# Layer-norm statistics in a fused attention and feed-forward kernel: x's on ScalarE before the batches, the next stage's after them, and the ranked exponentials with a bias

**Profiler page.** The page is one execution under the profiler, slowest core; times in us unless marked ns, Lnnn a source line. Parts: engine busy times, 40 slices in busy tenths (PEclk is TensorE's granted clock), DMA queues, the critical chain, the costliest instruction groups (busy, mean ns, idle before and its releaser), DMA issues. The chain is left out here.

```text
span 1503.4 us, 24492 instructions
## 1 busy us (share of the span) xinstructions
PE 1203.0 (80%) x7028; PEld 869.8 (58%) x7032; DVE 887.9 (59%) x2553; ACT 580.3 (39%) x1116; POOL 466.2 (31%) x749
## 2 busy tenths in 40 slices
PE   2597999999857756584958793868999989999997
PEld 1395677777646545373746672655666645555554
DVE  8998999999234643452625363565766634453534
ACT  2324566665322113252635331634666641212110
POOL 2237344555450336326141704622221000000000
PEclk9858999999979978697978896876999999999999
DMA  9000000000007412383823731625100000000000
GB/s 267 0 2 1 1 1 1 1 1 1 1 8 192 143 43 80 107 252 97 262 80 91 259 101 56 96 70 136 16 13 10 2 1 1 14 0 14 0 14 15
DMA packets 92463, 91.98 MB, mean 61 GB/s; under 512 B 27057, under 2 KB 77747, under 8 KB 92341
## 3 DMA queue, kind: packets, MB, share of 16 engines
q1 hardware_dynamic: 80052, 65.32, 14.5%
q0 software_dynamic: 12288, 25.18, 6.8%
HBM read 75.79 MB, written 14.68 MB: 60 GB/s over the span
## 5 line engine op out<-in xcount | busy, mean ns | idle before, releaser
L2263 PE MATMUL gq_psH<-gq_xT,gq_w 128*128 (+1 forms) x564 | 102.9, 309 | 53.3 <-ACT gq_act L1981 28.4
L2263 PEld LDWEIGHTS gq_psH<-gq_xT,gq_w 128*128 128x128 f32 x564 | 83.4, 209 | 81.6 <-issue 76.6
L3503 ACT ACTIVATE m_silu<-m_psG 128x512 f32<-128x512 f32 x48 | 28.7, 597 | 215.3 <-PE m_psU L3623 215.3
L2273 PE MATMUL gq_psY<-leaf_w,gq_hT 128*128 (+1 forms) x282 | 95.2, 422 | 20.0 <-issue 14.3
L3556 DVE TENSOR_TENSOR m_act<-m_silu,m_psU 128x512 f32<-128x512 f32 x48 | 33.0, 687 | 122.5 <-ACT m_silu L3503 107.7
L1865 POOL DMA_INDIRECT gq_x<-rows_x,gq_token_i x48 | 47.0, 979 | 174.0 <-PE gq_psX L2252 105.6
L3623 PE MATMUL m_psG<-m_xnT,m_gate 128*128 128x512 f32 x192 | 91.2, 597 | 2.1 <-PEq L192 2.1
L3623 PE MATMUL m_psU<-m_xnT,m_up 128*128 128x512 f32 x192 | 91.4, 599 | 0.0
L2149 DVE SCALAR_TENSOR_TENSOR gq_hT<-gq_xT,unit_leaf,gq_act 128x128 f32<-128x128 f32 x141 | 49.6, 352 | 61.7 <-issue 28.6
L1981 ACT ACTIVATE gq_act<-gq_psH,leaf_b 128x128 f32<-128x128 f32 x141 | 51.4, 365 | 75.4 <-remote 41.5
L783 DVE MATCH_REPLACE8 s_product_a_rest<-a_top,s_product_a_rest 128x256 f32<-128x256 f32 x192 | 76.1, 408 | 0.3 <-issue 0.3
(11 more groups left out here) (574 smaller groups left out, 3063.6 us busy)
## 6 DMA issues: line engine op xcount, KB each, us to landing
leaf_w<-in_group_w SPq DMA_DIRECT2D x128, 128.0 KB
leaf_w<-in_group_w SPq DMA_DIRECT2D x64, 256.0 KB
a_w<-in_L_xattn_W SPq DMA_DIRECT2D x2, 1024.0 KB, 11.9
rows_x<-token_rows SPq DMA_DIRECT2D x8, 256.0 KB, 5.4
sorted_y_q<-gq_y SPq DMA_DIRECT2D x16, 128.0 KB, 3.9
sorted_y_k<-rows_ahead SPq DMA_DIRECT2D x16, 128.0 KB, 4.4
sorted_y_v<-gq_y SPq DMA_DIRECT2D x16, 128.0 KB, 1.7
rows_f<-token_rows SPq DMA_DIRECT2D x8, 256.0 KB
```

The source lines that it names most:

```text
L2263: last = pe.matmul(psH[n % 2][:, 0:P], w1[n % 3][:, c, :], xT[:, c, bass.ds(g * -P + u * P, P)], start=(c == 0), stop=(c == DC - 1))
L2273: pe.matmul(psY[n % 3][:, 0:D], hT[n % 2][:], weights.w2[:, bass.ds(g * D, D)], start=True, stop=True).then_inc(y_ps, 1)
```

**Starting point.**

- time, median of 3 runs: 1381.75 us (1381.48 to 1383.94)
- span of the profiled execution: 1503.4 us
- VectorE (DVE) busy, 0 to 87 us: 77.48 us
- VectorE busy, 87 to 448 us: 287.33 us
- TensorE (PE) busy, 87 to 448 us: 315.49 us
- ScalarE (ACT) busy, 87 to 448 us: 180.65 us
- GpSimd (POOL) busy, 87 to 448 us: 188.95 us
- VectorE and TensorE busy, 200 to 240 us: 38.20 us and 38.23 us
- TensorE's granted clock, 87 to 125 us and 160 to 390 us: 0.58 and 1.00 of full
- VectorE's pair sum of a batch (L808), first and eighth: 117.4 and 378.4 us

**Computes.**

```python
# stage 1: x = x + xattn(layernorm(x), ctx, ...); per batch of 256 tokens
x_text = layernorm(x)                                     # mean and variance of x
Q, K, V = x_text @ Wq, ctx @ Wk, ctx @ Wv                 # 4 heads of 32
scores = einsum('bthd,bghd->bhtg', Q, K) / sqrt(32)
topv, topi = lax.top_k(scores, 32)
probs = softmax(topv, axis=-1)                            # scattered back, mean over the heads
c_t = einsum('btg,bgd->btd', attn_mean, V)
u = layernorm(x_text, g_norm_in, b_norm_in)               # a second factor from the same statistics
scale_in, shift_in = split(c_t @ W_film_in + b_film_in, 2)
y = s4d(u * (1 + mod_gate * scale_in) + mod_gate * shift_in)   # long convolution by rfft, irfft
scale_out, shift_out = split(c_t @ W_film_out + b_film_out, 2)
xt = x_text + y * (1 + mod_gate * scale_out) + mod_gate * shift_out
xt = xt + gelu(layernorm(xt, g_ffn, b_ffn) @ W1 + b1) @ W2 + b2
x = x + layernorm(xt, g_norm_out, b_norm_out)
# stage 2: x = x + ffn(layernorm(x), ...), which begins with the statistics of x and
xn = (h - mean(h)) / sqrt(std(h, ddof=1) + 1e-5)          # h = layernorm(x)
# then tree-routed leaves for q, k, v, attention and a routed feed-forward;
# stage 3: cross-attention of 16 heads; stage 4: a mixture of 8 experts
```

**Modification.** Three things are changed in the first stage. The statistics of x are no longer taken by VectorE: ScalarE sums each tile (Copy with an accumulated output), GpSimd turns the sums into negative means, ScalarE sums the squares about them, and GpSimd makes the factors; this is done in three groups (batch 0, batch 1, batches 2 to 7), all ahead of step 0. The second stage's statistics of batches 0 to 4 are taken together in step 7 and those of batches 5 and 6 in step 9, with GpSimd's factors in the same two groups. And VectorE's subtraction before the exponentials is gone: ScalarE takes eight exponentials of 128x32, one for each row group, with the largest as bias.

```diff
-    reached_apart(pool, x_var, f)          # factors of batch f, from bn_aggr
+    pool.wait_ge(x_squared, group + 1)     # factors of a group
+    pool.wait_ge(x_centred, group + 1)
+    do(pool.tensor_scalar(x_var1[:, q], x_var1[:, q], 1.0 / D, None, ALU.mult))
...
-                    if ST <= i + 3 < B:
-                        factors(i + 3)
-                    if 0 <= i - 4 < NEXT - 2:
-                        next_factors(i - 4)
...
+                    if m == B - 1:
+                        next_factors(0, NEXT - 2)
...
+                def sums(group):
+                    q = tiles_of(group)
+                    for t in range(q.start, q.stop):
+                        alone(act.activation(unread[:], core.x[:, t, :], ACT.Copy,
+                                             accum_out=x_sum[:, t:t + 1]))
+                    act.activation(unread[:, 0:1], unread[:, 0:1], ACT.Copy).then_inc(x_summed, 1)
+                    act.wait_ge(x_summed, group + 1)
+                def squares(group):
+                    act.wait_ge(x_centred, group + 1)
+                    q = tiles_of(group)
+                    for t in range(q.start, q.stop):
+                        alone(act.activation(unread[:], core.x[:, t, :], ACT.Square,
+                                             bias=x_less[:, t:t + 1],
+                                             accum_out=x_var1[:, t:t + 1]))
+                    act.activation(unread[:, 0:1], unread[:, 0:1], ACT.Copy).then_inc(x_squared, 1)
+                    act.wait_ge(x_squared, group + 1)
...
                 def top_exponents(b):
                     reached(act, ranked, b)
-                    act.activation(etop[:], etop[:], ACT.Exp, scale=scale
-                                   ).then_inc(etop_sb.s, 1)
+                    for j in range(R):
+                        last = act.activation(etop[:, j, :], top[:, j, :], ACT.Exp,
+                                              bias=nmax[:, j:j + 1], scale=scale)
+                    last.then_inc(etop_sb.s, 1)
...
+                act.wait_ge(x_first, 16)
+                sums(0)
+                squares(0)
                 act.wait_ge(loaded, 16 * N_LOADS)
...
                 projected(0)
+                act.wait_ge(core.loads[0], 16)
+                sums(1)
                 scores_out(0)
+                squares(1)
                 film_folded()
...
                 for n in range(B // 2 - 1):
                     keys_out(n)
-
+                sums(2)
+                squares(2)
                 exponents(0)
...
-                    if ST <= i + 3 < B:
-                        x_stats(i + 3)
-                    if 0 <= i - 3 < NEXT - 1:
-                        next_stats(i - 3)
+                    if m == B - 1:
+                        next_stats(0, NEXT - 2)
                     if has(b):
...
                         eight(b, 3)
-                        do.wait()
-                        released(dve, etop_sb, b)
-                        dve.tensor_tensor(etop[:], top[:], top[:, :, 0].unsqueeze(2)
-                                          .to_broadcast([P, R, TOPK]), ALU.subtract
-                                          ).then_inc(ranked.s, 1)
+                        reached(dve, ranked, b)
                         take(3, range(HALF))
                         shares_of(b)
...
-                dve.wait_ge(x_first, 16)
-                x_stats(0)                 # among the table work; x_stats(1) likewise
                 dve.wait_ge(given, 3)
```

More of the change, by code:

```diff
@@ L319, in first_stage @@
         wvT = sb("a_wv_turned", [P, DC, 2 * CP])
-        neg_mask, half = sb("a_neg_mask", [P, 1]), sb("a_minus_half", [P, ST])
-        x_st, x_mv = sb("a_x_stats", [P, NT, 6]), sb("a_x_mean_var", [P, NT, 2])
+        neg_mask, half = sb("a_neg_mask", [P, 1]), sb("a_minus_half", [P, NT])
+        x_sum, x_less, x_var1 = (sb("a_x_" + n, [P, NT]) for n in ("sum", "minus_mean", "var"))
+        unread = sb("a_unread", [P, D], BF16)
         x_r1, x_r2 = sb("a_x_rstd", [P, NT]), sb("a_x_rstd_again", [P, NT])
         x_off, x_var2 = sb("a_x_offset", [P, NT]), sb("a_x_norm_var", [P, NT])
-        n_st, n_hold = sb("a_next_stats", [P, ST, 6]), sb("a_next_hold", [P, ST])
+        n_st, n_hold = sb("a_next_stats", [P, NEXT * ST, 6]), sb("a_next_hold", [P, NEXT * ST])
+        n_half = [sb("a_next_" + n, [P, NEXT * ST]) for n in ("minus_half", "plus_half")]
         st, mv = sb("a_stats", [P, 2, ST, 6]), sb("a_mean_var", [P, 2, ST, 2])
@@ L350, in first_stage @@
                                                                     "bias_rest"))
-        x_var, x_rs, xn_sb = sig("a_x_var"), sig("a_x_rstd"), sig("a_xn")
+        x_rs, xn_sb = sig("a_x_rstd"), sig("a_xn")
+        x_summed, x_centred, x_squared = (core.sem("a_x_" + n) for n in ("summed", "centred",
+                                                                         "squared"))
         xT_ps, xT_sb = sig("a_xT_ps"), sig("a_xT_sb")
@@ L372, in has, with tiles_of @@
             return 0 <= n < B
+        def tiles_of(group):
+            return slice(*(ST * b for b in ((0, 1), (1, 2), (2, B))[group]))
         STEPS = range(-2, B + 2)
@@ L407, in _ @@
                 wide = [P, ST, D]
-                def factors(f):
-                    q, n = slice(f * ST, (f + 1) * ST), ST
-                    reached_apart(pool, x_var, f)
[L413 to L418, removed]
-                    rstd_of(pool, do, x_r2[:, q], x_var2[:, q], half[:, 0:n]).then_inc(x_rs.s, 1)
@@ L421, in next_factors, with centres @@
[L421 to L426, removed]
+                def centres(group):
+                    q = tiles_of(group)
+                    pool.wait_ge(x_summed, group + 1)
+                    pool.tensor_scalar(x_less[:, q], x_sum[:, q], -1.0 / D, None, ALU.mult
+                                       ).then_inc(x_centred, 1)
@@ new lines, in factors @@
+                def factors(group):
+                    q = tiles_of(group)
+                    n = q.stop - q.start
+                    pool.wait_ge(x_squared, group + 1)
+                    pool.wait_ge(x_centred, group + 1)
+                    do(pool.tensor_scalar(x_var1[:, q], x_var1[:, q], 1.0 / D, None, ALU.mult))
+                    do(rstd_of(pool, do, x_r1[:, q], x_var1[:, q], half[:, 0:n]))
+                    do.mark(pool.tensor_tensor(x_off[:, q], x_less[:, q], x_r1[:, q], ALU.mult))
+                    do(pool.tensor_tensor(x_var2[:, q], x_var1[:, q], x_r1[:, q], ALU.mult))
+                    do(pool.tensor_tensor(x_var2[:, q], x_var2[:, q], x_r1[:, q], ALU.mult))
+                    rstd_of(pool, do, x_r2[:, q], x_var2[:, q], half[:, 0:n]).then_inc(x_rs.s, 1)
@@ L428, in film_gains, with next_factors @@
+                def next_factors(first, end):
+                    reached_apart(pool, n_var, end - 1)
+                    q = slice(first * ST, end * ST)
+                    n = q.stop - q.start
+                    do(standard_factors(core, pool, do, tokens.factor[:, q], n_hold[:, 0:n],
+                                        tokens.mv[:, q, 1], [h[:, 0:n] for h in n_half]))
                 def film_gains():
@@ L485, in step @@
                             biased.then_inc(last_biased, 1)
-                            for n in range(NEXT - 2, NEXT):
-                                next_factors(n)
+                            next_factors(NEXT - 2, NEXT)
                         released(pool, o_sb, z)
@@ L534, in _ @@
                 pool.tensor_copy(neg_mask[:], neg_mask[:]).then_inc(picked, 1)
-                factors(0)
-                factors(1)
+                for n, value in enumerate((-0.5, 0.5)):
+                    do(pool.memset(n_half[n][:], value))
+                for group in range(3):
+                    centres(group)
+                    factors(group)
                 pool.wait_ge(tables, 2)
@@ L575, in keys_out @@
                 def keys_out(n):
+                    if n == 0:
+                        act.wait_ge(asked, 3)
                     reached(act, keys_ps, n)
@@ L579, in keys_out @@
                                    ).then_inc(keys_sb.s, 1)
+                alone = Chain(act, core.sem("a_act_sums"))
+                def sums(group):
+                    q = tiles_of(group)
+                    for t in range(q.start, q.stop):
[5 more added lines that the diff above has]
+                    act.wait_ge(x_centred, group + 1)
+                    q = tiles_of(group)
+                    for t in range(q.start, q.stop):
[4 more added lines that the diff above has]
+                    act.wait_ge(x_squared, group + 1)
                 def x_normal(f):
-                    reached(act, x_rs, f)
+                    reached(act, x_rs, min(f, 2))
                     if f >= SLOTS:
@@ L715, in _ @@
                 act.activation(tmask[:], tmask8[:], ACT.Copy, scale=1.0 / H0).then_inc(masks, 1)
-                act.wait_ge(x_first, 16)
                 x_normal(0)
@@ L719, in _ @@
```

(37 more changed lines are left out.)

**Effect.** The edit cost 0.52% of the run time.

The changed kernel took 1388.27 us (median of 13 runs, 1385.12 to 1391.38), the kernel before 1381.54 us beside it. The ratio is 1.0052, 95% interval 1.0035 to 1.007: slower by 6.7 us, where 9.6 us less were forecast. One of the 13 runs of the kernel before took 1622.98 us, and the ratio leaves it out.

A forecast was written before the change was run, and what follows sets the result against it. VectorE was taken to set the pace until the eighth batch's pair sum at 378.4 us, TensorE close behind. Gains of 2.2 + 1.6 + 5.8 = 9.6 us gave 1372 us, between 1367 and 1377.5.

The forecast's parts named there:

- VectorE sets the pace up to the eighth pair sum: First stage until 378.4 us: VectorE sets the pace, TensorE close behind, so only work leaving VectorE's queue before then counts.
- TensorE's wait of about 1.0 us a step can be won, 5.8 us in all: Steps 1 to 6: VectorE loses 1.9 to 2.9 us each, but TensorE's waits limit the gain to 6 x 0.97 = 5.8.
- the eight exponentials cost some 0.3 us in step 0 and nothing in steps 1 to 6: ScalarE's eight exponentials give back some 0.3 of step 0's 1.9 us; no cost was counted in steps 1 to 6.
- 3.8 us are gained up to the second pair sum: First stage's start: about 2.2 us net gained ahead of the first pair sum, and 1.6 in step 0.
- the moved statistics cost nothing behind the eighth pair sum: After 378.4 us: moved statistics fall into VectorE's 22 us wait of step 7, GpSimd's factors into its own gaps.
- The feared way: ScalarE's large group: accumulating passes over 1.0 us outlast its 24.41 us gap, GpSimd's work comes 12 us late, 1386 us; slower 6%.

**Why the prediction was wrong.**

The main cause is that eight small exponentials on ScalarE, 1.80 us in place of one of 0.42 us, stand in a closed loop that sets the length of a steady step, so these steps went from 37.3 to 38.7 us and in part, where TensorE's clock fell, to 40.0. Put into the kernel before alone, the eight exponentials took it to 1389.41 us against 1382.65 (ratio 1.0047, 1.0023 to 1.0071). The changed kernel with one exponential and the subtraction back took 1376.84 us (0.9973, 0.9951 to 0.9995).

"Step 1" to "step 6" below are the six stretches between the second and the eighth pair sum.

- **That VectorE sets the pace up to the eighth pair sum: wrong in steps 1 to 5.** This is the step that failed. VectorE was busy for 35 of 37.3 us and had hardly a wait, which looks like a bound. But the loop was 37.3 us too: TensorE's products of the pair sum, 28.2 us later ScalarE's copy of the projection, a table load of 1.28 us, the exponentials, VectorE's shares, ScalarE's eight scalings (3.30 us), VectorE's masks and pair sum, TensorE again. With statistics and subtraction both gone from VectorE (33.5 us busy) and one exponential on ScalarE, the step stayed 37.3 us. In steps 0 and 6 VectorE did set the pace: in the kernel before ScalarE waited there 8.01 and 3.36 us for its subtraction, and with the statistics moved and one exponential step 6 took 36.0 us for 37.2.
- **That TensorE's wait of about 1.0 us a step can be won, 5.8 us in all: wrong.** The 0.68 us of most steps is the closing link of that loop, not slack. It was still 0.68 us when VectorE had less work, and grew to 2.06 and 3.54 us with eight and sixteen exponentials. The average was also too high for a steady step: the six waits that made 5.8 us include one of 1.85 us ahead of step 1, and the five of steps 1 to 5 were 0.68 to 0.97 us. Of the 5.8 us the changed kernel got nothing.
- **That the eight exponentials cost some 0.3 us in step 0 and nothing in steps 1 to 6: wrong, and the term that turned the sign.** In the steady steps ScalarE is not waiting for the ranking at all; it comes late from TensorE's projection and a table load (the exponential began at 335.14 us, ranking and subtraction were done at 334.05). The wait that ended last was on the other side, and so the whole 1.38 us counted, 6.9 us over steps 1 to 5.
- **The clock: not foreseen.** After TensorE's longer waits the granted clock fell in some steps. That cost 3.3 of the 10.2 us lost in steps 1 to 5, and it fell again in step 6, which lost 1.6 us.
- **That 3.8 us are gained up to the second pair sum: right in kind, too large.** It was 2.6 us. Step 0 gained 1.7 us where 1.6 were counted; ahead of the first pair sum it was 0.9 us (117.41 to 116.50) where 2.2 were counted. One term there was too small: the eight exponentials were taken as 1.4 us and took 1.80. The new passes of ScalarE also put a table load of 1.28 us behind the wait for the first maxima, where it had been loaded ahead; whether that table load held anything up was not tried.
- **That the moved statistics cost nothing behind the eighth pair sum: right.** The eighth pair sum was 9.2 us late and the second stage 8.5 us.
- **The feared way, that passes with accumulated output are too slow for ScalarE's gap: not it.** The large group ran from 62.95 to 78.13 us, its passes about 0.54 and 0.63 us apart, and ScalarE then idled for 11.64 us. GpSimd's film gains began at 88.39 us for 87.54.

**What to carry to other kernels.**

Two engines that are both nearly full may both be paced by a loop that runs through a third: before work is taken off the fuller one, follow one period from an instruction back to itself, and note for each instruction on it which of its two inputs came last. A short regular wait on an engine that is 95% busy can be the closing link of such a loop, and not slack, as the 0.68 us in every step were here. Splitting one small instruction into eight to save VectorE a subtraction pays only where ScalarE is waiting for VectorE; here, in the steady steps, the subtraction was free and the split was not.

**What the runs showed of the hardware that was not expected.**

- TensorE's granted clock could fall after a wait of only 2 us, and more often after the longer waits. The six profiles have 42 waits for the pair sum, from the second one on. After the 20 of 1.85 us or less the sixteen products always took 2.02 us; where the clock was read, in five steps of the changed kernel with one exponential, it stayed at 1.00, the 2.4 GHz level. After the 12 of 2.06 to 2.11 us the products were slow six times (three of five in the changed kernel, two of five with eight exponentials alone in the kernel before). After the nine of 3.54 us or more they were slow nine times. The mean clock over the 4 us from their start on was 0.61 and 0.73 in two steps of the changed kernel, and 0.50, the 1.2 GHz level throughout, in one with sixteen exponentials; the sixteen products took up to 3.75 us for 2.02. In the last step of the kernel before TensorE waited 3.33 us and the products took 2.02 us all the same, so the wait alone does not decide it; what else does was not isolated.
- ScalarE's small instructions are nearly all fixed cost: 308 ns mean for 128x32 and 294 ns for 128x16, against 417 ns for 128x256 without a pointer bias.
- A pass of ScalarE with accumulated output is two instructions, the second of 0.19 us, so that such passes of 128x256 began 0.53 us apart, as the timeline of the changed kernel shows:

```profile
62.95 0.41 ACT L606 ACTIVATE a_unread<-x_tokens 128x256 bf16<-128x256 f32 x1
63.25 0.19 ACT L606 ACTIVATION_READ_ACCUMULATOR a_unread<-x_tokens 128x1 f32 x1
63.48 0.42 ACT L606 ACTIVATE a_unread<-x_tokens 128x256 bf16<-128x256 f32 x1
```
